# First expert layer routed in halves, the last router turned round, and eight dummy products ahead of the gates

**Trace summary.** One profiled execution on the slowest core, in us unless ns is written; L12 is line 12 of the kernel. 1 busy time (PEld: TensorE's weight loads), 2 busy tenths in 40 slices (PEclk: granted clock), 3 DMA queues, 4 the chain that ended last, 5 costly groups with the idle time before them and its releaser, 6 DMA issues.

```text
span 228.9 us, 3411 instructions
## 1 busy us (share of the span) xinstructions
PE 192.6 (84%) x1253; PEld 84.8 (37%) x1253; DVE 143.1 (63%) x286; ACT 109.9 (48%) x181; POOL 73.3 (32%) x95
## 2 busy tenths in 40 slices
PE   6978787719999889988996999758979999999881
PEld 4317432214362222222333767423552355333220
DVE  2548779668679766678653757673432355756762
ACT  2298578025687956500035546734235775555200
POOL 7640494033999000000052237782400360000000
PEclk9997557665997999999997979999985999999999
DMA  5529182000000000000000000000000000101011
GB/s 174 133 76 120 32 292 91 0 1 0 0 6 0 0 3 0 0 0 3 0 0 0 3 0 4 0 0 0 3 1 0 0 3 0 46 3 46 3 46 46
DMA packets 5760, 6.49 MB, mean 28 GB/s; under 512 B 2008, under 2 KB 5368, under 8 KB 5616
## 3 DMA queue, kind: packets, MB, share of 16 engines
q1 hardware_dynamic: 5024, 5.62, 9.6%
q10 hardware_dynamic: 720, 0.66, 1.3%
HBM read 4.01 MB, written 1.05 MB: 22 GB/s over the span
## 4 chain that ended last, share of the span: by engine, by line
PE 56%; DVE 17%; ACT 11%; issue 6%; POOL 5%; DMA 2%; SPq 1%; DVEq 0%
PE ps L846 6%; PE ps L368 5%; PE ps L670 5%; PE ps L857 4%; PE ps L645 4%; PE ps L870 4%; PE ps L622 3%; PE ps L362 3%; PE ps L524 3%; ACT hidden_of_all_tokens L378 2%; POOL hidden_of_all_tokens L372 2%; DMA x_resid<-in_x 2%; POOL gated_x L1687 2%; PE ps L571 2%; PE ps L657 2%
## 5 line engine op out<-in xcount | busy, mean ns | idle before, releaser
L372 POOL TENSOR_TENSOR hidden_of_all_tokens<-hidden_of_all_tokens 128x512 f32<-128x512 f32 x16 | 17.6, 1112 | 55.0 <-DVE hidden_of_all_tokens L386 54.9
L1129 ACT ACTIVATE hidden_of_all_tokens<-ps,bn_shift,bn_scale 128x512 f32<-128x512 f32 x32 | 23.2, 775 | 20.0 <-PE ps L846 20.0
L1554 DVE SCALAR_TENSOR_TENSOR gated_x<-ps,bn_shift_negated,hidden_of_all_tokens 128x512 f32<-128x512 f32 x32 | 22.5, 745 | 14.8 <-PE ps L860 13.6
L378 ACT ACTIVATE hidden_of_all_tokens<-ps,weights 128x512 f32<-128x512 f32 x16 | 10.9, 679 | 41.1 <-PE ps L368 41.1
L1432 DVE TENSOR_TENSOR hidden_of_all_tokens<-hidden_of_all_tokens,ps 128x512 f32<-128x512 f32 x32 | 20.4, 682 | 8.7 <-PE ps L657 8.5
L393 DVE TENSOR_TENSOR x_normed<-hidden_of_all_tokens 128x512 f32<-128x512 f32 x16 | 14.9, 944 | 16.5 <-ACT hidden_of_all_tokens L380 16.5
L1035 ACT ACTIVATE hidden_of_all_tokens<-ps,weights 128x512 f32<-128x512 f32 x32 | 19.9, 684 | 9.5 <-PE ps L645 9.2
L846 PE MATMUL ps<-x_normed,weights 64*64 64x512 f32 x128 | 23.2, 657 | 0.2 <-ACT hidden_of_all_tokens L1129 0.2
L368 PE MATMUL ps<-hidden_of_all_tokens,weights 128*128 128x512 f32 x32 | 17.6, 649 | 6.4 <-POOL hidden_of_all_tokens L372 6.2
L645 PE MATMUL ps<-x_normed,weights 64*64 64x512 f32 x128 | 18.4, 665 | 1.4 <-ACT hidden_of_all_tokens L1035 1.4
L870 PE MATMUL ps<-gated_x,weights 64*64 64x512 f32 x32 | 16.5, 596 | 2.0 <-DVE x_resid L1562 1.4
(11 more groups left out here) (276 smaller groups left out, 382.2 us busy)
## 6 DMA issues: line engine op xcount, KB each, us to landing
weights<-in_weights SPq DMA_DIRECT2D x1, 2087.5 KB, 8.0
out_x<-x_resid SPq DMA_DIRECT2D x8, 128.0 KB, 2.4
hidden_of_all_tokens<-hidden_of_all_tokens SPq DMA_DIRECT2D x7, 128.0 KB, 3.8
x_resid<-in_x ACTq DMA_DIRECT2D x4, 128.0 KB, 3.0
x_resid<-in_x SPq DMA_DIRECT2D x4, 128.0 KB, 4.3
weights<-in_weights SPq DMA_DIRECT2D x1, 419.0 KB, 5.5
taps_shifted<-taps_padded SPq DMA_DIRECT2D x9, 18.1 KB
weights<-in_weights SPq DMA_DIRECT2D x1, 130.0 KB, 2.3
```

The lines of the kernel that those rows point to most:

```text
L372: pool.tensor_tensor(SQ[:, cols(q)], XC[:, cols(q)], XC[:, cols(q)], ALU.mult).then_inc(sq_ready, 1)
L1129: act.activation(h1_tile(t), tile_of(t, Z1_BANK), ACT.Relu, bias=bn_c[:, p:p + 1], scale=bn_a[:, p:p + 1]).then_inc(h1_ready, 1)
L1554: dve.scalar_tensor_tensor(HW[:, t % PAIRS].rearrange("p (b n) -> p b n", n=N), tile_of(t, Z2_BANK).rearrange("p (b n) -> p b n", n=N), ne ...
```

**Timings so far.**

- median of 3 runs: 230.22 us (229.54 to 231.65)
- the profiled execution: 230.78 us
- its span, first to last instruction: 228.9 us
- TensorE busy, mean granted clock: 84%, 0.894
- VectorE, ScalarE, GpSimd busy: 63%, 48%, 32%

**Task.**

```python
x = x + L0_conv(ln_c(x))        # x * mask * channel and spatial gates; the mask needs a quantile per image
t = to_tokens(x)
t = t + moe(ln_t(t))            # first expert layer, 8 experts, the best two of each token
x = from_tokens(t)
x = x + L1_conv(ln_c(x))        # attention
t = to_tokens(x)
t = t + L1_ffn(ln_t(t))         # all 8 experts, weights from a softmax over the mean of all images

def moe(tokens):
    probs = softmax(tokens @ router_w.T)
    rw, re = top_k(probs, 2);  rw = rw / rw.sum(-1)
    combine = zeros(N, E).at[n, re].set(rw)
    out = tokens                # so X takes the normalised tokens as well as the experts' sum
    for e in range(E):
        out += combine[:, e] * (gelu(tokens @ w1[e] + b1[e]) @ w2[e] + b2[e])

def L1_ffn(x):
    feat = mean(x, axis=0);  w = softmax(feat @ Wr + br)       # one weight for each token and expert
    h = relu(bn(x @ W1));  h = relu(bn(h @ W2));  y = h @ Wo
    return sum over experts of y * w
```

**Patch.** First router: the 32 tiles are routed in two halves `g` of 16. Each half has its own pair of logit banks, its own Tanh, parts, transposes (`moe_turn`) and copy of the rows (`shares_out`). The second half's VectorE work stands between the scalings of the first eight steps. On TensorE `route` and `moe_up` alternate, `route(0)` stands ahead of the last variance product, AHEAD is 8, and the third quarter adds into bank 4 instead of 3. GpSimd's additions to X move behind the batch normalisation's constants, in pieces of 256 columns that follow the scalings; ScalarE's six small copies move behind the last Gelu.

Last router: the stationary and the moving side are exchanged, so a product gives 8 rows of 256 tokens; VectorE copies them, TensorE transposes them back. In the fourth normalisation the attention products and centrings come ahead of the variance of the second quarter, centring uses other banks, VectorE copies the last quarter before it scales the second, the first three `f_up` stand among the routing products, and the exponential of the logits stands behind the fourth Relu.

Dummies: `keep_clock` issues two products ahead of the branch on the quantile, two behind it, and four behind the product that spreads the quantile.

The diff, cut:

```diff
-            return ((0, 1, 5, 6), (4, 5, 6, 7), (0, 1, 4, 5), (2, 2, 0, 1))[n][q]
+            return ((0, 1, 5, 6), (4, 5, 6, 7), (0, 1, 4, 5), (2, 2, 5, 6))[n][q]
...
-        LOGIT_BANK = (0, 1)
-        TURN_BANK = (2, 0)
+        LOGIT_BANK = ((0, 1), (3, 2))
         Z_BANK = (4, 5, 6, 7)
-        CB_BANK = (2, 0, 1)
-        Y_BANK = 3
-        AHEAD = 10
-        SHARES_AT = 6
+        CB_BANK = (0, 1, 2)
+        Y_BANK = (3, 3, 4, 3)
+        AHEAD = 8
+        SHARES_AT = 2
+        TURNED = 8
...
+            keep_clock(pe, WT, 0, 2)
             pe.wait_ge(branch_ready, 1)
...
+            keep_clock(pe, WT, 0, 2)
             pe.wait_ge(gt_ready, 1)
             pe.matmul(PS[:, 2, 0:BH], w("half_sel"), gt8[:, :], start=True, stop=True).then_inc(gt_spread, 1)
+            keep_clock(pe, WT, 0, 4)
...
+            def route(q):
+                pe.wait_ge(t_ready, NQ + q + 1)
+                if q == 2:
+                    pe.wait_ge(ln_taken, 2 * NQ)
+                for j in range(4 * q, 4 * q + 4):
+                    for h, rows in enumerate((LO, HI)):
+                        last = pe.matmul(PS[:, LOGIT_BANK[q // 2][h], cols(j % 8, E)], T[rows, cols(j, P)], w("router", rows), start=True, stop=True)
+                last.then_inc(logits_ready, 1)
+
+            pe.wait_ge(late_in, 16)
             for q in range(NQ):
                 pe.wait_ge(gated_ready, q + 1)
                 pe.matmul(PS[:, center_bank(1, q)], w("center"), U[:, cols(q)], start=False, stop=True, skip_group_check=True).then_inc(xc_ready, 1)
-            for q in range(NQ):
+            for q in range(NQ - 1):
                 ln_pe_var(pe, 1, q)
-
-            pe.wait_ge(late_in, 16)
-            pe.wait_ge(sw_out, NQ)
-
-            def route(q):
-                pe.wait_ge(t_ready, NQ + q + 1)
-                for j in range(4 * q, 4 * q + 4):
-                    for h, rows in enumerate((LO, HI)):
-                        last = pe.matmul(PS[:, LOGIT_BANK[h], cols(j, E)], T[rows, cols(j, P)], w("router", rows), start=True, stop=True)
-                last.then_inc(logits_ready, 1)
+            route(0)
+            ln_pe_var(pe, 1, NQ - 1)
...
+            def moe_turn(g):
+                pe.wait_ge(combine_ready, 3 * g + 3)
+                if g == 0:
+                    pe.wait_ge(parts_ready, 1)
+                    pe.wait_ge(ln_taken, 2 * NQ)
+                else:
+                    pe.wait_ge(hs_ready, 2 * TURNED - 2)
+                bank = (CB_BANK[0], CB_BANK[2 * TURNED % 3])[g]
+                for j in range(8):
+                    last = pe.transpose(PS[:, bank].bitcast(BF16)[:, cols(j, P)], combine3[:, 16 * g + 2 * j:16 * g + 2 * j + 2].rearrange("p t s -> p (t s)"), ident16[:, :])
+                last.then_inc(ct_ready, 1)
+
+            def moe_bias(u):
+                if u:
+                    pe.wait_ge(y_taken, (0, 1, 1, 2)[u])
+                if u == 2:
+                    pe.wait_ge(gelu_done, 2 * STEPS - 3)
+                for k in range(PARTS):
+                    for h, out in enumerate((LO, HI)):
+                        pe.matmul(PS[out, Y_BANK[u]], B2[:, k, cols(h, C)], CT[:, cols(u)], start=k == 0, stop=False)
...
-            route(0)
             pe.wait_ge(xc_copied, 2 * NQ)
             moe_up(0)
+            route(1)
             moe_up(1)
-            for q in range(1, NQ):
-                route(q)
-            for s in range(2, AHEAD):
-                moe_up(s)
-
-            pe.wait_ge(parts_ready, 1)
-            pe.wait_ge(combine_ready, 3)
-            pe.wait_ge(ln_taken, 2 * NQ)
-            for g in range(2):
-                for j in range(8):
-                    last = pe.transpose(PS[:, TURN_BANK[g]].bitcast(BF16)[:, cols(j, P)], combine3[:, 16 * g + 2 * j:16 * g + 2 * j + 2].rearrange("p t s -> p (t s)"), ident16[:, :])
-                last.then_inc(ct_ready, 1)
-            pe.wait_ge(ct_out, 2)
+            route(2)
+            moe_up(2)
+            route(3)
+            moe_up(3)
+            moe_up(4)
+            moe_turn(0)
+            moe_up(5)
             moe_share(0)
+            moe_up(6)
+            moe_up(7)
             for s in range(STEPS):
                 if s + AHEAD < STEPS:
                     moe_up(s + AHEAD)
                 if s + 1 < STEPS:
                     moe_share(s + 1)
                 moe_down(s)
+                if s == TURNED - 2:
+                    moe_turn(1)
...
-                    for jj in range(2):
-                        last = pe.matmul(PS[:, 4, cols(jj, E)], T[:, b * N + jj * P:b * N + (jj + 1) * P], w("f_wr"),
-                                         start=b == 0 and jj == 0, stop=b == BH - 1 and jj == 1, skip_group_check=True)
+                    last = pe.matmul(PS[0:E, 4, 0:N], w("f_wr"), T[:, cols(b, N)], start=b == 0, stop=b == BH - 1)
...
-            attend(2)
-            ln_pe_var(pe, 3, 1)
-            attend(3)
-            pe.wait_ge(q_copied, BH)
-            center3(2)
-            f_route(0)
-            center3(3)
-            ln_pe_var(pe, 3, 2)
-            f_route(1)
-            ln_pe_var(pe, 3, 3)
-            f_route(2)
-            f_route(3).then_inc(fl_ready, 1)
...
+            attend(2)
+            attend(3)
+            center3(2)
+            ln_pe_var(pe, 3, 1)
+            center3(3)
+            pe.wait_ge(q_copied, BH)
+            pe.wait_ge(xc_copied, 3 * NQ + 2)
+            ln_pe_var(pe, 3, 2)
+            f_up(0)
+            ln_pe_var(pe, 3, 3)
+            f_route(0)
+            f_route(1)
+            f_up(1)
+            f_route(2)
+            f_route(3).then_inc(fl_ready, 1)
+            f_up(2)
+            pe.wait_ge(fl_chain, 1)
+            for jj in range(2):
+                last = pe.transpose(PS[:, 4, cols(jj, E)], fl_rows[:, cols(jj, P)], w("ident", slice(0, E), slice(0, E)))
+            last.then_inc(fl_ready, 1)
...
-            f_up(0)
-            f_up(1)
+            f_weights_rows()
             f_mid(0)
-            f_weights_rows()
-            f_up(2)
             pe.wait_ge(t3_out, 1)
             f_weights_spread(0)
             f_weights_spread(1)
             f_bias_spread()
-            f_up(3)
             f_weights_spread(2)
             f_weights_spread(3)
+            f_up(3)
             f_up(4)
...
+            def shares_tanh(g):
+                act.wait_ge(lead_ready, g + 1)
+                act.activation(lead[:, cols(g, TILES // 2)], lead[:, cols(g, TILES // 2)], ACT.Tanh, scale=0.5).then_inc(tanh_ready, 1)
+
+            for s in range(STEPS):
                 moe_gelu(s)
-            act.wait_ge(lead_ready, 1)
-            act.activation(lead[:, :], lead[:, :], ACT.Tanh, scale=0.5).then_inc(tanh_ready, 1)
-            for s in range(SHARES_AT, STEPS):
-                moe_gelu(s)
-                if s == SHARES_AT + 2:
-                    act.wait_ge(bn_chain, 5)
-                    act.wait_ge(zeroed, 4)
-                    for own in (LO, HI):
-                        for k, of in enumerate((LO, HI)):
-                            act.activation(c2[own, k::HALVES], bn_c[of, PAIRS:], ACT.Copy).then_inc(c2_out, 1)
-                    for k, own in enumerate((LO, HI)):
-                        act.activation(c2_rows[own].rearrange("p g e -> p (g e)")[:, k::E + HALVES], bn_c[own, PAIRS:], ACT.Copy).then_inc(c2_ready, 1)
+                if s == SHARES_AT - 1:
+                    shares_tanh(0)
+                if s == AHEAD + 3:
+                    shares_tanh(1)
...
+            ln_act_rstd(act, 3, 1, 1)
             act.wait_ge(bn_chain, 5)
-            f_h1(0)
-            act.wait_ge(fl_chain, 3)
+            ln_act_rstd(act, 3, 2, 1)
+            f_h1(0, 0)
+            ln_act_rstd(act, 3, 3, 1)
+            f_h1(0, 1)
+            f_h1(1)
+            act.wait_ge(fl_chain, 4)
             act.activation(f_logits[:, :, :], f_logits[:, :, :], ACT.Exp).then_inc(fe_ready, 1)
-            f_h1(1)
             f_h1(2)
...
+            logits_out(0)
+            route_max(0, best)
+            route_key(0)
+            route_choose(0, is_best)
+            route_max(0, second)
+            route_key(0)
+            route_choose(0, is_second)
+            route_lead(0)
+            route_shares(0)
+            route_combine(0)
+            route_parts(0)
+            logits_out(1)
+            route_max(1, best)
+            shares_out(0)
...
+            moe_scale(0)
+            route_key(1)
+            moe_scale(1)
+            route_choose(1, is_best)
+            moe_scale(2)
+            route_max(1, second)
+            moe_scale(3)
+            route_key(1)
+            route_choose(1, is_second)
+            route_lead(1)
+            moe_scale(4)
+            moe_add(0)
+            moe_scale(5)
+            route_shares(1)
+            route_combine(1)
+            moe_scale(6)
+            route_parts(1)
+            moe_scale(7)
+            shares_out(1)
+            for s in range(TURNED, STEPS):
...
```

(41 more changed lines are left out.)

119 lines of the change are left out of this document (70 added, 49 removed).

**Forecast.** The prediction took TensorE, busy for 84% of the span, to carry the chain, with time won where it waits or runs slowly. 230.8-4.7 (first router, dummies included)-2.3 (last router) = 223.8 us, range 220.6 to 227.4.

**Effect.** Run time went down by 3.3%.

| | before | after |
|---|---|---|
| median of 20 runs | 230.48 us (228.86 to 233.19) | 227.06 us (220.78 to 232.63) |
| the profiled execution | 230.78 us | 226.98 us |
| its span | 228.9 us | 225.1 us |
| mean granted clock | 0.894 | 0.880 |

The medians stand at 0.985. The ratio with an interval is 0.967 (0.961 to 0.972); it leaves out runs more than 1.5% above the fastest of their kernel, which of the changed kernel are 17 of 20, so it tells what the change can give and the median what it mostly gives. The forecast was 223.8 us, the range 220.6 to 227.4.

What follows compares the result with a forecast made beforehand.

Steps and rivals of the forecast that it cites:

- rival 2: Clock falls behind the last router, over the last loop's first steps; that part gives about 0: 226.1 us, chance 0.18.
- rival 4: Dummies ahead of the second normalisation fail, centring still at 1.2 GHz: +1.4 us, 225.2 us, chance 0.09.
- their -4.7 us: Second normalisation through the first expert layer: net gain from halved routing and scalings, dummies included.
- Last router: Reordered fourth normalisation and turned-round routing: -1.3 us at equal clock, another -2.3 if the clock stays at 2.4 GHz.
- the middle of the clock's part: Last router: -2.3 us taken, between bounds +0.7 and -3.7, as the clock's fall could not be seen beforehand.
- Dummies: Around the quantile's product, second normalisation: cost 0, centring at 2.4 GHz; -1.4 us, bounds +1.4 and -2.0.
- Additions and halving: First router: scalings without additions gain 2.0 us, 1.1 given back; first share near 73.1 against 81.13, 8.0 us earlier.
- rival 3: First router: a half costs nearly the whole, routing 2.5 us longer to the first share; 226.3 us, chance 0.11.
- What is left of the 8.0: First expert loop: four more "ups" 4.1 us and transposes 0.6 lost, bias waits gone 1.4; net 4.7 us kept.
- the bound of 2.5 us for four: Moved additions to X colliding with the second half's routing: four collisions cost 0 to 2.5 us, 0 taken.
- The middle: The stages between first expert layer and fourth normalisation: unchanged, 0 us.
- Rival 5: Low clock through TensorE's last stage, a stretch of L us costing L/2: slower, 232.8 us at L = 16, chance 0.04.

Runs made afterwards that it cites:

- halves_alone: The changed kernel without dummies and without the new last router, leaving routing in halves and moved additions; 227.09 us, ratio to before 0.985.
- dummies_alone: The kernel before with the eight dummies and nothing else; 231.25 us, ratio to before 1.001.
- experts_alone: The changed kernel with the last router of before, keeping halves in the first router and dummies; 225.14 us, ratio to before 0.981.
- adds_early: The changed kernel with GpSimd's additions to X back in their old place; 233.71 us in four runs, no ratio given.
- router_alone: The kernel before with only the last router turned round and its normalisation's end reordered; 230.22 us, ratio to before 0.995.
- no_dummies: The changed kernel without its eight dummies; 226.59 us, ratio to before 0.984.

**Why the prediction came out as it did.**

The range held, the sign was right, and the point was 3.3 us below the median. The mechanism was right; two terms did not come, and one was larger than its working. The range held by 0.3 us, and that is luck in part: its upper end stands for rivals 2 and 4 together, and the prices of both came. Stages 2 to 4 still gave their -4.7 us, because the rest of the change won more there than forecast: in halves_alone, without dummies, they take 60.7 us against 66.0, where the forecast less the dummies' part was -3.3.

*Last router, the step that failed: "I take the middle of the clock's part, **-2.3 us**".* What came is rival 2, as it was priced: nothing. The clock fell behind the wait that the prediction named (1.63 us ahead of the weights' transposes), and at 1.2 GHz three "ups" stood ahead of the second "mid". The bounds were right: -3.7 forecast for a kept clock, 25.76-29.44 = -3.68 measured with three dummies added; the order alone 1.0 for a forecast 1.3, the clock's part 29.43-26.73 = 2.7 (old order, 6.8 us low and none) for 2.3. By the prediction's own parts, 1.3 and 2.3, the middle is -2.45 and the bound -3.6; that changes nothing. The table shows how the gain hid: both orders lose 0.3 to 0.4 us for each us at 1.2 GHz (new 25.76, 29.43 and 30.98 at 0, 10.2 and 13.7 us; old 26.73, 27.90 and 28.8 to 29.4 at 0, 3.4 and 6.8), and the new order met the longer stretch. Two smaller terms missed: the logits came at the same distance from the first scaling as before (14.53 us), not 0.4 earlier; the weights came 2.7 us earlier in the stage, not 3.3.

*Dummies, the second: "The clock is at 2.4 GHz when they begin, so I take 0 for their cost".* In before it was; in the profiled run of after it was not, and from the spread to the negated quantile went 2.61 us instead of 1.76. In eight profiled kernels with the four dummies ahead of the product this took 1.94 to 2.62, in those without 1.76 or 1.77; the 1.94 is dummies_alone, the only one whose clock was at 2.4 GHz when they began. The gain was 0.2 to 0.7 us in the changed order (14.90 from the negated quantile to the start of the last scaling, 15.12 to 15.57 in kernels with moved additions and no dummies), not 1.5. In the old order of routing it was 1.2 to 1.7 (14.59 in dummies_alone, 15.82 and 16.27 without), so the forecast size fits the kernel it was read from. Net, in the changed kernel, about 0 instead of -1.4; rival 4's price without its reason, since centring did get 2.4 GHz. By whole kernels the pairs with and without dummies differ by +0.5, +0.9 and -2.0 us. These do not price them: the -2.0 is experts_alone against halves_alone, whose profiled run is 2.25 us longer in the middle and 2.0 us shorter in stages 2 and 6. By stage 2 only the four behind the product pay: 17.36 us against 17.58 and 18.03 without any.

*Additions and halving: more than forecast, and the split stays open.* Stage 2 without dummies took 1.3 to 2.2 us less (17.58 and 18.03 against 19.33 and 19.78), where the prediction gave 0.9 to the additions' move. In stage 3 the operations took 0.29 for a forecast 0.30, the share came at 73.62 for 73.1, and rival 3 falls. But the prediction put that gain on halving, and adds_early puts 5.2 of the 6.2 us on the moved additions and the clock that the long wait cost there. That share holds in the halved order alone. In the order of before fewer operations stand beside the additions, which end at 71.93 us; besides the 1.38 of the earlier trace rows these two:

```profile
68.90 0.49 DVE L1394 TENSOR_TENSOR tie_key<-logits,best_logit 128x256 f32<-128x256 f32 x1
...
71.29 0.93 DVE L1400 TENSOR_TENSOR is_best<-tie_key_max,weights 128x256 f32<-128x256 f32 x1
```

The three are 1.5 us longer than 0.42 each. So moving the additions alone would bring some 1.5 of the 6.2 us in stage 3 (an estimate from these rows; that kernel was not run), halving with the additions early brought 1.0 in the one trace taken, which has a low clock in it, and both together 6.2: the two parts bring more together than apart, and how to share the gain between them stays open. The prediction had priced the additions' move only at the scalings, while the earlier trace rows showed a collision within routing.

*What is left of the 8.0: right.* 34.87-31.84 = +3.0 for a forecast +3.3; the step between "downs" stayed 2.25 us; the second half's routing met the additions within the bounds (one operation at 0.85 us instead of 0.29; the bound of 2.5 us for four is not worked out there, and its nearest rows give 0.9 to 1.0 each) and was hidden by TensorE, which waits for 0.7 us in all of stage 4.

*The middle: wrong by 0.7, and no part of the change.* Windows over it, in after, in dummies_alone and in halves_alone:

```profile
108.50:152.50 44.00, 37.11 (x305) 24.48 (x304) 26.60 (x51) 22.31 (x43) 22.16 (x21) 0.88 0.00 1
```

```profile
114.20:155.10 40.90, 33.10 (x305) 21.49 (x304) 26.54 (x52) 22.26 (x43) 22.16 (x21) 1.00 0.00 1
```

```profile
108.60:154.20 45.60, 38.71 (x305) 25.41 (x304) 26.70 (x51) 22.40 (x43) 22.19 (x21) 0.85 0.00 1
```

The same 305 products take 40.9 us at a mean clock of 1.00 and 45.6 at 0.85. It does not go by the kernel: experts_alone and halves_alone, alike there, differ by 2.25 us. What sets where the clock falls in a given run was not tried.

Rival 5 did not come: no profiled run has the low clock through the last stage. Its price of L/2 was too high for the start of that stage, where 0.3 to 0.4 us were lost for each us.

**What to carry to other kernels.**

When a chain on one engine is shortened, ask which idle time of TensorE is left in it and what runs right behind: here three dummies in a wait of 1.63 us were worth 3.7 us of that stage in the traces, because TensorE-bound work followed. Put such dummies, or better useful products, where the next product cannot be late by them even at 1.2 GHz; the four ahead of a product on the chain cost up to 0.86 us, the four behind it nothing. When VectorE's work and GpSimd's are moved apart, count every VectorE operation with two inputs that stands beside it, before and after, not only the one that looked long; and do not give two parts of a change shares of a gain before each has been tried without the other.

**What was not expected of the hardware.**

One kernel's runs can differ by 5%, and the clock goes with it: the changed kernel's twenty went from 220.78 us at a mean granted clock of 0.925 to 232.63 at 0.869, and its time follows that clock (correlation -0.90), while before's lie within 4.3 us. The Trainium skill (TensorE: Matmul & The Clock Gate, section What's actually happening) says that one kernel meets the low clock for differing numbers of products from run to run; the granted clocks of these runs agree in kind, though their products were not counted. It puts the cost of the ramp at under 1% of a typical kernel; the profiled run of this one has four stretches at 1.2 GHz, and its runs differ by more.

A stretch of low clock that cost nothing can become dear by the change itself. Before, 67.8 to 71.2 us was at 1.2 GHz while TensorE waited for routing, and stage 3 took the same 14.4 us as in router_alone, whose clock was at 2.4 GHz there. With routing halved, no_dummies met 1.2 GHz from 66.1 to 72.9 us, and stage 3 took 10.51 instead of 8.21 us.
